# Two-byte edge keys and new column cuts in a relational graph network on one core

## The chip, the cores and the metric

The kernel runs on one NeuronCore of a Trainium2 chip. The metric is the device time of one execution in microseconds. Five engines work side by side, each with its own queue in order: TensorE (matrix products, PE in the profile, its weight loads PEld), VectorE (DVE), ScalarE (ACT), GpSimd (POOL), and SyncE (SP), which here issues the loads. They wait for each other on semaphores.

## What is computed

1250 nodes with 768 features, 40000 edges of three types. The features are normalised and cut at zero, a 128-wide embedding of the node's type is put beside them, and three graph convolutions follow, of 896, 768 and 768 outputs; the input is added at the end:

```python
def rgcn_conv(h, src, dst, edge_type, w_rel, w_root, bias):
    xw = jnp.einsum('nd,rde->rne', h, w_rel)
    msg = xw[edge_type, src]
    count = jax.ops.segment_sum(onehot, dst, num_segments=num_nodes)
    inv = jnp.where(count > 0, 1.0 / jnp.maximum(count, 1.0), 0.0)
    msg = msg * inv[dst, edge_type][:, None]
    agg = jax.ops.segment_sum(msg, dst, num_segments=num_nodes)
    return agg + h @ w_root + bias

h = jnp.maximum(_layernorm(x, axis=-1), 0.0)
h = jnp.concatenate([h, node_emb[node_type]], axis=-1)
h = jax.nn.relu(rgcn_conv(h, ..., w_rel1, w_root1, b1))
h = jax.nn.relu(rgcn_conv(h, ..., w_rel2, w_root2, b2))
h = jax.nn.relu(rgcn_conv(h, ..., w_rel3, w_root3, b3))
return x + h
```

The edges are sorted by their target node.

## The kernel before

Instead of gathering messages edge by edge, the kernel builds a matrix of counts once: `counts[source, relation, target]`, in half precision, how many edges of a relation lead from a source to a target. The sum over edges is then a matrix product with it, for each layer and each block of 128 output columns.

*Preparation (to about 87 us).* VectorE works out four keys per edge (line 643 on): the column of the one-hot row in its window of 12 targets, relation and source tile; the source's row in its tile; and two more for edges whose target lies beyond the window. TensorE turns them (line 1070), ScalarE copies them out of PSUM into `keys_t`, in single precision (line 456), then zeroes the counts (line 462) and takes the square root for the norms (line 466). Normalised features are turned into `h_a`, split into a high and a low half-precision part. All products of the kernel are made of three passes: high by high, high by low, low by high.

*Counting (87 to 281 us).* 160 groups of 250 edges, in 40 rounds of four. For each group, two one-hot rows of 360 columns per edge half: VectorE makes seven of eight by comparing `iota_h` with a key (`hot_rows`, line 778), ScalarE the eighth from its distance to the key. The 128-wide source rows are made by GpSimd (line 445) and ScalarE (line 517). Two matmuls (line 1097) count a group, and VectorE adds the result into its window of the counts (line 784). Between the groups TensorE already does messages and root products of the first two blocks, three matmuls at a time. A loop for edges beyond the window (line 912 on) runs only where there are any.

*Blocks (from 300 us).* Seven, six and six blocks, for each of them: messages (line 1140), ten node tiles by 384 columns for three relations; the root product (line 1159), which streams the activations `h_in` over all 1250 node columns; and the gather (line 1195), which streams the rows of `counts`, three relations by ten tiles by two halves, over all 1250 columns. Root product and gather cut the 1250 columns into three chunks (`CHUNKS`), each into a PSUM bank of 512 columns of its own. The node degrees are made once in the same chunks (line 1320). VectorE scales and adds a relation chunk by chunk (lines 965 and 972), ScalarE takes the root product (line 563). For the first block of layer 0, and the second, the order is other: their messages and root products lie in the count, their gathers behind it. Layer 0 has six full feature tiles and one of embeddings (lines 1168 and 1186), layer 1 has seven, layer 2 six, so a block's root product has 54, 63 or 54 matmuls.

A row of `counts` is padded to 1264 columns (2528 bytes), a row of `h_in` is 1250 columns (2500 bytes).

Of the kernel before, what the change touches and what calls it, by code (L numbers as in the profile page):

```python
# [46 lines left out]
BLOCKS = sum(T)  # L47


CHUNKS = ((0, 417), (417, 417), (834, 416))  # L50
CHUNK = 417
BANK = 512

H0_CHUNKS = tuple((c, min(BANK, N - c)) for c in range(0, N, BANK))
# [2 lines left out]
SUB = 125  # L57
SUBS = 2
GROUPS = EDGES // (SUB * SUBS)
# [47 lines left out]
F16 = mybir.dt.float16  # L107
BF16 = mybir.dt.bfloat16
I32 = mybir.dt.int32
ALU = mybir.AluOpType  # L110
ACT = mybir.ActivationFunctionType
# [64 lines left out]
def gnn_kernel(nc, x, src, dst, edge_type, node_type, node_emb,  # L176
# [5 lines left out]
    with ExitStack() as ctx:  # L182
        def sb(name, shape, dt):
            return ctx.enter_context(nc.sbuf_tensor(name, shape, dt))

        def sem(name):
            return ctx.enter_context(nc.semaphore(name))
# [15 lines left out]
        zero = sb("zero", [P, 1], F32)  # L203
        part = sb("part", [P, CHUNK], F32)
        ident = sb("ident", [P, P], F32)
# [16 lines left out]
        flat_i = inv[:].rearrange("p r n -> p (r n)")  # L222
# [44 lines left out]
        ring_src = flat_ih[:, RING * SUBS * WIN_COLS:RING * SUBS * (WIN_COLS + P)].rearrange(  # L267
            "p (s u c) -> p s u c", s=RING, u=SUBS)
        used = RING * SUBS * (WIN_COLS + P) // 2
        keys_t = flat_i[0:SUB, used:used + 4 * SUBS * GROUPS].rearrange("p (a u g) -> p a u g", a=4, u=SUBS)  # L270
        used += 4 * SUBS * GROUPS
        iota_h = flat_i[:, used:used + WIN_COLS // 2].bitcast(F16)
        used += WIN_COLS // 2
        row_i = flat_i[0:1, used:used + GROUPS].bitcast(I32)
# [14 lines left out]
        trio = ctx.enter_context(nc.psum_tensor("trio", [P, 2, 3, BANK], F32))  # L289
# [3 lines left out]
        keys_made, keys_turned, keys_kept = sem("keys_made"), sem("keys_turned"), sem("keys_kept")  # L293
# [158 lines left out]
        def _(act):  # L452

            for a in range(4):
                act.wait_ge(keys_turned, a + 1)
                nc.scalar.activation(keys_t[:, a], trio[0:SUB, a % 2, a // 2, 0:SUBS * GROUPS].rearrange(
                    "p (u g) -> p u g", u=SUBS), ACT.Copy).then_inc(keys_kept, 1)

            act.wait_ge(consts_made, 7)
            for j in range(0, NODE_TILES, ZERO_TILES):  # L460
# [98 lines left out]
            def take_root(l, g, to, from_set=ROOT_SET):  # L559

                act.wait_ge(root_ready, g + 1)
                for c, (c0, cw) in enumerate(CHUNKS):
                    last = nc.scalar.activation(to[:, c0:c0 + cw], trio[:, from_set, c, 0:cw], ACT.Identity,
# [68 lines left out]
        def _(dve):  # L632
            steps = Steps(dve, dve_step)
            then = steps.then
            V = nc.vector
# [138 lines left out]
            def hot_rows(g, slot):  # L774

                dve.wait_ge(group_counted, g + RING_CREDIT - RING + 1)
                for u in range(SUBS - (slot in ACT_SLOTS)):
                    ins = V.tensor_scalar(ring_main[0:SUB, slot, u, :], iota_h[0:SUB, :],  # L778
                                          keys_t[:, 0, u, bass.ds(g, 1)], None, ALU.is_equal)
                ins.then_inc(main_hot, 1)  # L780

            def add_window(bank, first):
                view = counts[:, :, :, bass.ds(first, WIN)]
                return V.tensor_tensor(view, view, trio[:, 1, bank, 0:WIN_COLS].rearrange(  # L784
                    "p (j r d) -> p j r d", j=NODE_TILES, r=RELS), ALU.add)

            def first_of(g, groups=1):

                return nc.values_load_multi_w_load_instructions(
                    row_i[0:1, bass.ds(g, groups)], engines=(mybir.EngineType.DVE,), min_val=0, max_val=N - 1,  # L790
                    skip_runtime_bounds_check_because="minima of dst, whose values number the N nodes")[1]
# [78 lines left out]
            def count_rounds(it, rounds=1, between=None):  # L870

                firsts = first_of(it * RING, rounds * RING)
                for n in range(rounds):
                    for slot in range(RING):
                        g = (it + n) * RING + slot
                        add_group(g, slot % 2, firsts[n * RING + slot])
                        hot_rows(g + RING, slot)
                    if between is not None:
                        between(n)
# [6 lines left out]
            for slot in range(RING):  # L886
                hot_rows(slot, slot)
# [25 lines left out]
            with dve.If(most > 0):  # L913
                dve.wait_ge(group_added, GROUPS + BANK_CREDIT)
                far_steps = Steps(dve, far_step)
                with dve.Fori(0, GROUPS) as g:
                    first = first_of(g)[0]
                    with dve.Fori(1, most + 1) as s:
                        v = dve.snap(g * most + s)

                        start = dve.snap((first + s * WIN) % (LAST_WIN + 1))
                        shift, rel, inside, key = far[:, 0:1], far[:, 1:3], far[:, 3:5], far[:, 5:7]
                        far_steps.base, far_steps.count = (v - 1) * FAR_STEPS, 0
                        fthen = far_steps.then
                        fthen(V.tensor_scalar(shift, iota_h[0:SUB, bass.ds(s, 1)], float(WIN), None, ALU.mult))
                        fthen(V.tensor_scalar(rel, keys_t[:, 3, :, bass.ds(g, 1)].rearrange("p u g -> p (u g)"),
                                              shift, None, ALU.subtract))
                        fthen(V.tensor_scalar(inside, rel, 0.0, None, ALU.is_ge))
                        fthen(V.tensor_tensor(key, keys_t[:, 2, :, bass.ds(g, 1)].rearrange("p u g -> p (u g)"),
                                              rel, ALU.add))  # L930
                        fthen(V.tensor_tensor(key, key, inside, ALU.mult))
                        fthen(V.scalar_tensor_tensor(out=key, in0=rel, scalar=float(WIN), in1=key,
                                                     op0=ALU.is_lt, op1=ALU.mult))
                        fthen(V.tensor_scalar(key, key, -1.0, None, ALU.add))
                        for u in range(SUBS):
                            V.tensor_scalar(ring_main[0:SUB, 0, u, :], iota_h[0:SUB, :], key[:, u:u + 1],
                                            None, ALU.is_equal)
                            ins = V.tensor_scalar(ring_src[0:SUB, 0, u, :], iota_h[0:SUB, 0:P],
                                                  keys_t[:, 1, u, bass.ds(g, 1)], None, ALU.is_equal)
                        ins.then_inc(far_hot, 1)  # L940
                        dve.wait_ge(far_counted, v)
                        add_window(0, start).then_inc(far_added, 1)
                        dve.wait_ge(far_added, v)
# [5 lines left out]
            for r in range(RELS):  # L949
                dve.wait_ge(degrees_ready, r + 1)  # L950
                for c, (c0, cw) in enumerate(CHUNKS):
                    ins = V.tensor_scalar(inv[:, r, c0:c0 + cw], trio[:, r % 2, c, 0:cw], 1.0, None, ALU.max)  # L952
# [7 lines left out]
            def add_relation(l, g, r, to, flip):  # L960

                dve.wait_ge(rel_ready, RELS * g + r + 1)
                for c, (c0, cw) in enumerate(CHUNKS):
                    nth = 9 * g + 3 * r + c
# [83 lines left out]
        def _(pe):  # L1048
# [106 lines left out]
            def root_pass(l, k, n, first, final, to_set):  # L1155

                pw, ph = ((0, 0), (0, 1), (1, 0))[n]
                for c, (c0, cw) in enumerate(CHUNKS):
                    last = M.matmul(trio[:, to_set, c, 0:cw],  # L1159
# [5 lines left out]
            def root_embeddings(g, to_set):  # L1165
                pe.wait_ge(emb_split, g + 1)
                for c, (c0, cw) in enumerate(CHUNKS):
                    last = M.matmul(trio[:, to_set, c, 0:cw], emb_w[0:EMB_ROWS, RELS * P:MATS * P],
# [22 lines left out]
            def gather_tile(msgs, r, slot, j, rows, start, stop):  # L1191

                for pm in range(2):
                    for c, (c0, cw) in enumerate(CHUNKS):
                        last = M.matmul(trio[:, slot, c, 0:cw],  # L1195
# [166 lines left out]
```

## Time and profile before

| | us |
|---|---|
| median of three runs | 1656.19 (1655.89 to 1656.49) |
| the profiled execution | 1655.89 |
| its span, first to last instruction | 1654.0 |
| TensorE busy | 1537.3 (93%) |
| VectorE busy | 754.6 (46%) |
| ScalarE busy | 415.4 (25%) |
| GpSimd busy | 160.2 (10%) |
| mean granted clock of TensorE | 0.972 |

Busy time is the union of an engine's instructions. A matmul's recorded length overlaps the next one's (a mean of 339 ns for the gather's), so the pace of a series is read from the time that the whole series takes, divided by its count.

### The profile page before, as it was taken

How to read it: one execution, taken by the hardware profiler on the slowest of the kernel's cores; microseconds unless marked ns; L12 is line 12 of the kernel's file. 1: busy time of each engine (PE TensorE's matmuls, PEld its weight loads, DVE VectorE, ACT ScalarE, POOL GpSimd, SP SyncE). 2: the span in 40 equal slices, each digit the busy share in tenths (PEclk: the TensorE clock that was granted, in tenths of full speed). 3: DMA queues.
4: the chain of work that ended last, by engine and by line, in shares of the span. 5: the costliest groups of instructions: out<-in, count | busy, mean ns of one | idle time of the engine just before them, and what ended most of it. 6: DMA issues, size and time to landing. Idle time of an engine off the chain costs nothing.

```text
span 1654.0 us, 28583 instructions
## 1 busy us (share of the span) xinstructions
PE 1537.3 (93%) x8768; PEld 862.3 (52%) x8768; DVE 754.6 (46%) x1326; ACT 415.4 (25%) x742; POOL 160.2 (10%) x420
## 2 busy tenths in 40 slices
PE   1369698999999999999999999999999999999997
PEld 1224253555555555555565656555555655556564
DVE  6879797862434333334434242433333242333323
ACT  5678787012021202111111202020211112011110
POOL 2077776000000000000000000000000000000000
PEclk9669799999999999999999999999999999999998
DMA  6611110011120202020211111020301011020100
GB/s 227 214 39 46 39 39 7 0 38 45 38 63 20 64 18 82 19 63 20 64 31 52 44 38 60 23 63 19 96 3 54 16 54 44 25 69 0 44 15 16
DMA packets 96250, 79.07 MB, mean 48 GB/s; under 512 B 4194, under 2 KB 84720, under 8 KB 96216
## 3 DMA queue, kind: packets, MB, share of 16 engines
q1 hardware_dynamic: 88536, 74.80, 14.5%
q10 hardware_dynamic: 7680, 3.84, 0.8%
q8 instruction: 18, 0.29, 0.1%
q14 instruction: 16, 0.13, 0.0%
HBM read 74.79 MB, written 3.84 MB: 48 GB/s over the span
## 4 chain that ended last, share of the span: by engine, by line
PE 82%; POOL 8%; issue 6%; DVE 2%; ACT 1%; POOLq 0%; DMA 0%; DVEq 0%; SPq 0%
PE trio L1195 37%; PE pair L1140 33%; PE trio L1159 11%; POOL inv L445 5%; POOL inv L444 1%; ACT counts L462 1%; POOL h_b L323 1%; POOL inv L438 1%; DVE inv L956 0%; PE trio L1237 0%; PE trio L1320 0%; POOL inv L436 0%; PE pair L1186 0%; PE trio L1070 0%; DVE counts L784 0%
## 5 line engine op out<-in xcount | busy, mean ns | idle before, releaser
L1195 PE MATMUL trio<-counts,msg 128*128 (+2 forms) x3240 | 579.4, 339 | 0.5 <-DVE inv L952 0.5
L1195 PEld LDWEIGHTS trio<-counts,msg 128*128 (+2 forms) x3240 | 314.5, 97 | 262.0 <-issue 1.8
L1140 PE MATMUL pair<-w_split,h_a 128*128 128x384 f16 (+1 forms) x2340 | 401.0, 327 | 0.0
L1140 PEld LDWEIGHTS pair<-w_split,h_a 128*128 (+2 forms) x2340 | 230.9, 100 | 149.5 <-issue 10.8
L862 DVE SCALAR_TENSOR_TENSOR msg<-pair,sc,msg 128x384 f16<-128x384 f32 (+2 forms) x180 | 111.0, 617 | 430.4 <-ACT msg L551 428.6
L551 ACT ACTIVATE msg<-pair,sc 128x384 f16<-128x384 f32 (+2 forms) x180 | 104.6, 581 | 622.1 <-PE pair L1140 622.1
L965 DVE SCALAR_TENSOR_TENSOR part<-trio,sc,inv 128x417 f32<-128x417 f32 x171 | 111.5, 652 | 303.2 <-PE trio L1195 299.1
L1140 PE MATMUL pair<-w_split,h_b 128*128 128x384 f16 (+1 forms) x1260 | 205.7, 326 | 0.0
L1140 PEld LDWEIGHTS pair<-w_split,h_b 128*128 (+2 forms) x1260 | 126.6, 100 | 78.5
L1159 PE MATMUL trio<-h_a,w_split 128*128 128x417 f16 (+2 forms) x702 | 132.7, 340 | 0.0
L848 DVE SCALAR_TENSOR_TENSOR w_split<-w_raw,sc,w_split 128x2048 f16<-128x2048 f32 (+2 forms) x38 | 76.1, 2002 | 96.2 <-ACT w_split L492 94.6
L1097 PE MATMUL trio<-inv 125*128 125x360 f16 x320 | 79.0, 342 | 42.9 <-POOL inv L445 25.6
L445 POOL TENSOR_SCALAR inv<-inv 125x128 f16<-125x128 f16 x160 | 105.3, 658 | 0.0
L492 ACT ACTIVATE w_split<-w_raw,sc 128x2048 f16<-128x2048 f32 (+2 forms) x38 | 65.4, 1721 | 137.4 <-DMA w_raw<-in_L_gnn_w_root_dram 131.8
L972 DVE TENSOR_TENSOR acc<-acc,part 128x417 f32<-128x417 f32 x162 | 96.3, 594 | 6.4
L423 POOL PARTITION_ALL_REDUCE over_all<-local x6 | 2.2, 366 | 982.9 <-DVE local L808 973.7
L1159 PEld LDWEIGHTS trio<-h_a,w_split 128*128 128x128 f16 (+1 forms) x702 | 67.9, 97 | 55.5 <-issue 2.1
L784 DVE TENSOR_TENSOR counts<-counts,trio 128x360 f32 x160 | 84.3, 527 | 17.0 <-PE trio L1097 15.9
L778 DVE TENSOR_SCALAR inv<-inv 125x360 f16<-125x360 f16 x280 | 81.7, 327 | 0.0
L1097 PEld LDWEIGHTS trio<-inv 125*128 125x128 f16 x320 | 24.5, 99 | 87.1 <-POOL inv L445 48.3
L1159 PE MATMUL trio<-h_b,w_split 128*128 128x417 f16 x378 | 68.3, 340 | 0.0
L517 ACT ACTIVATE inv<-part,one 125x128 f16<-125x128 f16 x160 | 56.2, 389 | 12.6 <-PE trio L1097 12.4
(142 smaller groups left out, 707.7 us busy)
## 6 DMA issues: line engine op xcount, KB each, us to landing
w_raw<-in_L_gnn_w_rel_dram SPq DMA_DIRECT2D x39, 384.0 KB, 3.3
w_raw<-in_L_gnn_w_rel_dram SPq DMA_DIRECT2D x57, 256.0 KB, 3.3
w_raw<-in_L_gnn_w_rel_dram SPq DMA_DIRECT2D x39, 192.0 KB, 2.7
msg<-in_L_gnn_w_rel_dram SPq DMA_DIRECT2D x12, 448.0 KB, 5.4
w_raw<-in_L_gnn_w_root_dram SPq DMA_DIRECT2D x13, 384.0 KB, 3.8
w_raw<-in_L_gnn_w_root_dram SPq DMA_DIRECT2D x19, 256.0 KB, 4.6
w_split<-in_L_gnn_w_rel_dram SPq DMA_DIRECT2D x9, 448.0 KB, 5.4
h_b<-in_x_dram SPq DMA_DIRECT2D x6, 576.0 KB
```

The costliest lines, as they stand in the source:

```text
L445: pool.tensor_scalar(ring_src[0:SUB, slot, 0, :], iota_h[0:SUB, 0:P], ring_keys[:, slot:slot + 1], None, ALU.is_equal).then_inc(src_hot, 1)
L551: nc.scalar.activation(msgs[0][0:rows, bass.ds(j, 1), :].rearrange("p j e -> p (j e)"), pair[0:rows, bank, 0:RELS * P], ACT.Copy, scale=sc ...
L778: ins = V.tensor_scalar(ring_main[0:SUB, slot, u, :], iota_h[0:SUB, :], keys_t[:, 0, u, bass.ds(g, 1)], None, ALU.is_equal)
L784: return V.tensor_tensor(view, view, trio[:, 1, bank, 0:WIN_COLS].rearrange("p (j r d) -> p j r d", j=NODE_TILES, r=RELS), ALU.add)
L848: V.scalar_tensor_tensor(out=to[:, :, 1].rearrange("p k m e -> p k (m e)"), in0=raw.rearrange("p (k e) -> p k e", k=ks), scalar=c_(l, W_SC ...
L862: V.scalar_tensor_tensor(out=lo, in0=pair[0:rows, bank, 0:RELS * P], scalar=c_(l, M_SCALE)[0:rows], in1=hi, op0=ALU.mult, op1=ALU.subtract ...
L965: V.scalar_tensor_tensor(out=part[:, 0:cw], in0=trio[:, (r + 1 + flip) % 2, c, 0:cw], scalar=c_(l, REL_BACK), in1=inv[:, r, c0:c0 + cw], o ...
L972: V.tensor_tensor(to[:, c0:c0 + cw], to[:, c0:c0 + cw], part[:, 0:cw], ALU.add).then_inc(rel_added, 1)
L1097: ins = M.matmul(trio[:, 1, bank, 0:WIN_COLS], ring_src[0:SUB, slot, u, :], ring_main[0:SUB, slot, u, :], start=(u == 0), stop=(u == SUBS ...
L1140: last = M.matmul(pair[0:rows, bank, 0:RELS * P], stationary, moving, start=(i == 0), stop=(i == len(passes) - 1))
L1159: last = M.matmul(trio[:, to_set, c, 0:cw], w_split[:, bass.ds(k, 1), pw, RELS, :].rearrange("p k e -> p (k e)"), h_in[l][:, ph, bass.ds(k ...
L1195: last = M.matmul(trio[:, slot, c, 0:cw], msgs[pm][0:rows, bass.ds(j, 1), r * P:(r + 1) * P].rearrange("p j e -> p (j e)"), counts[0:rows, ...
```

## The change

The three chunks of node columns become 416, 416 and 418 wide. A second store of keys, `keys_h`, is kept in half precision in the place that the four single-precision keys took; single precision is kept for the first two keys alone, which ScalarE and GpSimd go on reading. ScalarE therefore makes six copies instead of four. VectorE's comparisons read the half-precision keys as their scalar operand.

```diff
-CHUNKS = ((0, 417), (417, 417), (834, 416))
-CHUNK = 417
+CHUNKS = ((0, 416), (416, 416), (832, 418))
+CHUNK = 418
...
-        keys_t = flat_i[0:SUB, used:used + 4 * SUBS * GROUPS].rearrange("p (a u g) -> p a u g", a=4, u=SUBS)
-        used += 4 * SUBS * GROUPS
+        keys_t = flat_i[0:SUB, used:used + 2 * SUBS * GROUPS].rearrange("p (a u g) -> p a u g", a=2, u=SUBS)
+        used += 2 * SUBS * GROUPS
+        keys_h = flat_i[0:SUB, used:used + 2 * SUBS * GROUPS].bitcast(F16).rearrange("p (a u g) -> p a u g", a=4, u=SUBS)
+        used += 2 * SUBS * GROUPS
...
             for a in range(4):
                 act.wait_ge(keys_turned, a + 1)
-                nc.scalar.activation(keys_t[:, a], trio[0:SUB, a % 2, a // 2, 0:SUBS * GROUPS].rearrange(
-                    "p (u g) -> p u g", u=SUBS), ACT.Copy).then_inc(keys_kept, 1)
+                turned = trio[0:SUB, a % 2, a // 2, 0:SUBS * GROUPS].rearrange("p (u g) -> p u g", u=SUBS)
+                if a < 2:
+                    nc.scalar.activation(keys_t[:, a], turned, ACT.Copy)
+                nc.scalar.activation(keys_h[:, a], turned, ACT.Copy).then_inc(keys_kept, 1)
...
                     ins = V.tensor_scalar(ring_main[0:SUB, slot, u, :], iota_h[0:SUB, :],
-                                          keys_t[:, 0, u, bass.ds(g, 1)], None, ALU.is_equal)
+                                          keys_h[:, 0, u, bass.ds(g, 1)], None, ALU.is_equal)
```

In the loop for far edges the same replacement of `keys_t` by `keys_h` stands at three more places.

## Rows read from the trace of the kernel before

**Rows 1.** Busy time by stretch; instructions in brackets, then granted clock, DMA share, GB/s.

```profile
core 0: us, PE busy (x) PEld busy (x) DVE busy (x) ACT busy (x) POOL busy (x), PEclk, DMA share, GB/s
0.00:87.00 87.00, 18.95 (x86) 16.62 (x86) 63.19 (x166) 56.66 (x52) 12.59 (x18) 0.81 0.60 210
87.00:281.00 194.00, 157.19 (x820) 74.06 (x820) 168.42 (x463) 153.19 (x418) 146.15 (x399) 0.89 0.12 36
300.00:364.00 64.00, 64.00 (x360) 34.92 (x360) 43.64 (x40) 4.71 (x3) 0.00 (x0) 1.00 0.08 25
760.00:1218.00 458.00, 458.00 (x2683) 264.76 (x2681) 172.12 (x217) 73.89 (x96) 0.43 (x2) 1.00 0.15 46
```

**Rows 2.** Waits of TensorE: line and releaser, us in total, times, longest.

```profile
PE trio L1237 <- DVE acc L1010: 4.9, 1, 4.9
...
PE trio L1195 <- DVE inv L952: 0.5, 1, 0.5
```

**Rows 3.** Waits of all engines from 300 to 1640 us, longest first.

```profile
ACT msg L551 <- PE pair L1140: 614.6, 170, 23.5
...
DVE part L965 <- PE trio L1195: 292.4, 55, 18.6
```

**Rows 4.** The chain of waits from 87 to 281 us, by line.

```profile
by line: POOL inv L445 40.1%; issue 32.4%; POOL inv L444 12.2%; POOL inv L438 4.6%; POOL inv L436 2.3%; DVE counts L784 1.9%; DVE inv L778 1.1%; PE trio L1097 1.0%; POOLq L436 1.0%; POOLq L433 1.0%; POOLq L442 0.8%; POOLq L437 0.7%; DVEq L7
```

**Rows 5.** The chain from 700 to 830 us: start, length, line, matmuls in it.

```profile
713.44 32.13 PE trio L1195 x180
745.58 11.23 PE trio L1159 x63
756.80 34.12 PE pair L1140 x210
790.93 32.02 PE trio L1195 x180
```

**Rows 6.** Two pieces of the same chain, at the degrees and in the last block.

```profile
290.43 7.97 DVE inv L956
...
1608.66 32.04 PE trio L1195 x180
```

**Rows 7.** Gathering and root matmuls, single lines: least, median, greatest ns; first and last start.

```profile
L1195 PE MATMUL trio<-counts,msg x3240: 337/339/351, 300.0 to 1640.3; 128*128 x153, 128*128 128x417 f16 x13, 98*128 98x417 f16 x12, 98*128 98x416 f16 x7
L1195 PE MATMUL trio<-counts,h_b x180: 337/339/343, 332.0 to 363.9; 128*128 x144, 128*128 128x417 f16 x12, 98*128 98x417 f16 x12, 128*128 128x416 f16 x6
L1159 PE MATMUL trio<-h_a,w_split x702: 337/340/350, 156.5 to 1608.3; 128*128 128x417 f16 x103, 128*128 128x416 f16 x51, 128*128 x22
L1159 PE MATMUL trio<-h_b,w_split x378: 337/340/343, 745.4 to 1143.4; 128*128 128x417 f16 x126, 128*128 128x416 f16 x63
```

**Rows 8.** VectorE's tensor_scalar lines, in the same columns.

```profile
L778 DVE TENSOR_SCALAR inv<-inv x280: 289/306/902, 83.7 to 277.7; 125x360 f16<-125x360 f16 x140
L661 DVE TENSOR_SCALAR h_a<-h_a x1: 416/416/416, 10.7 to 10.7; 80x500 f32<-80x500 f32 x1
L1010 DVE TENSOR_SCALAR acc<-acc x6: 801/802/814, 1287.8 to 1644.7; 128x1250 f32<-128x1250 f32 x6
L648 DVE TENSOR_SCALAR h_a<-h_a x2: 340/344/347, 6.8 to 7.1; 80x250 f32<-80x250 int32 x2
L999 DVE TENSOR_SCALAR acc<-acc,sc x12: 872/872/873, 336.2 to 1213.9; 128x1250 f32<-128x1250 f32 x12
```

**Rows 9.** ScalarE in order of time from 11.2 to 15.3 us; idle before in brackets.

```profile
12.37 0.44 ACT L456 ACTIVATE inv<-trio 125x320 f32<-125x320 f32 x1 [10.29 <-PE trio L1070]
13.21 0.44 ACT L456 ACTIVATE inv<-trio 125x320 f32<-125x320 f32 x1 [0.40 <-PE trio L1070]
...
14.89 0.44 ACT L456 ACTIVATE inv<-trio 125x320 f32<-125x320 f32 x1 [0.40 <-PE trio L1070]
15.22 3.35 ACT L462 ACTIVATE counts<-zero 128x3792 f32<-128x3792 f32 x1
```

**Rows 10.** The chain from 10 to 46 us, one piece.

```profile
15.32 16.25 ACT counts L462 x5
```

More of the change, by code:

```diff
@@ L925, in _ @@
                         fthen(V.tensor_scalar(shift, iota_h[0:SUB, bass.ds(s, 1)], float(WIN), None, ALU.mult))
-                        fthen(V.tensor_scalar(rel, keys_t[:, 3, :, bass.ds(g, 1)].rearrange("p u g -> p (u g)"),
+                        fthen(V.tensor_scalar(rel, keys_h[:, 3, :, bass.ds(g, 1)].rearrange("p u g -> p (u g)"),
                                               shift, None, ALU.subtract))
                         fthen(V.tensor_scalar(inside, rel, 0.0, None, ALU.is_ge))
-                        fthen(V.tensor_tensor(key, keys_t[:, 2, :, bass.ds(g, 1)].rearrange("p u g -> p (u g)"),
+                        fthen(V.tensor_tensor(key, keys_h[:, 2, :, bass.ds(g, 1)].rearrange("p u g -> p (u g)"),
                                               rel, ALU.add))
@@ L938, in _ @@
                             ins = V.tensor_scalar(ring_src[0:SUB, 0, u, :], iota_h[0:SUB, 0:P],
-                                                  keys_t[:, 1, u, bass.ds(g, 1)], None, ALU.is_equal)
+                                                  keys_h[:, 1, u, bass.ds(g, 1)], None, ALU.is_equal)
                         ins.then_inc(far_hot, 1)
```

## The prediction

> **What bounds the kernel now.** I read the table of stretches first, then TensorE's waits, then the chain of waits, and last the single lines. The stretches [rows 1] part the run in three: 87 us of preparation, 194 us in which edges are counted (TensorE busy 157.2, VectorE 168.4, ScalarE 153.2, GpSimd 146.2: no engine alone sets the pace), and from 300 us on TensorE without a gap: 64.00 of 64.00 us, 458.00 of 458.00, at a granted clock of 1.00 (its level of 2.4 GHz). "Busy" can flatter TensorE, since ends of matmuls are modelled; so I looked for what it waits for. Of the eleven rows in the list of its waits only two lie behind the count [rows 2]: 0.5 us for the degrees at its start, 4.9 us at the very end. The reverse is large: VectorE waits 292.4 us for gathering matmuls [rows 3]. So whatever each matmul of the last 1350 us costs or saves arrives at the end in full, and what VectorE or ScalarE do there costs nothing.
>
> In the counting stage the chain stands on GpSimd's source rows (40.1%) and on "issue" (32.4%); VectorE's one-hot rows carry 1.1%, its additions to the counts 1.9% [rows 4].
>
> **Edit 1, the chunks.** All 1250 node columns stay in three matmuls; only the cuts move. The piece to price is therefore the difference between 417, 417, 416 and 416, 416, 418.
> First the floor. 210 message matmuls of 384 columns follow each other in 34.12 us [rows 5], 162.5 ns each; 384 columns at 2.4 GHz are 160.0 ns, so one matmul costs its columns plus 2.5 ns. Three matmuls over 1250 columns would then cost 520.8 + 7.5 = 528.3 ns.
> What they do cost: a gather of 180 matmuls (60 such threes) takes 32.02 to 32.13 us [rows 5, 6]; I take 32.04, 534.0 ns per three. The root product, another moving operand and another stationary one, takes 11.23 us for 63, 534.8 ns per three [rows 5]. So the 417-wide lines carry about 6 ns per three that the 384-wide line lacks, on two unrelated operands. What sets the lines apart is their cuts: columns are two bytes wide, 417 is odd, so the second chunk begins and the first two end in the middle of a 4-byte word; 384 does neither. In the new cuts all lengths are even and the chunks begin 832 and 1664 bytes into the row, multiples of 32.
> I assume that this is the cause. For the gather, whose rows of counts are 2528 bytes apart (again a multiple of 32), I count the whole excess as gone: 32.04 - 60 x 0.5283 = 0.34 us per gather, times 19 blocks (the 3240 + 180 gathering matmuls of [rows 7], 180 per block) = 6.5 us. For the root product the rows of the activations are 2500 bytes apart and stay off the 32-byte grid, so all three chunks of most rows now begin off it. That this matters little is suggested by its 534.8 against the gather's 534.0. Its excess is 11.23 - 21 x 0.5283 = 0.135 us per 63; of its 702 + 378 matmuls [rows 7], 108 run inside the count of the first two blocks (54 in each, by the code), which leaves 324 threes, 15.4 times 63, or 2.1 us. The bounds are 0 and 2.1; I take the middle, 1.05. The degrees (30 matmuls for each relation) I leave out: all but the first 30 lie beside a reciprocal of 7.97 us [rows 6].
> The saving reaches the end, because nothing else is close: the weight halves, the message splits and the additions are work of engines that wait for TensorE [rows 3].
> On VectorE and ScalarE the same cuts only move two columns between instructions, three per relation as before: nothing.
>
> **Edit 2, the keys.** It changes the scalar operand of VectorE's one-hot rows from four bytes to two. Is there something to gain? The rows run 280 times at a median of 306 ns [rows 8]. Two tensor_scalar lines without a scalar column give VectorE's rate at four bytes: 500 elements 416 ns, 1250 elements 802 ns, so 0.515 ns per element and 159 ns fixed. Two with a scalar column: 250 elements 344 ns, 1250 elements 872 ns, so 0.528 and 212 fixed [rows 8]. A row of 360 at that rate would be 212 + 190 = 402 ns; at half of it 212 + 95 = 307. The row is at 306: it already runs at twice the four-byte rate, with the four-byte scalar. What is left of the scalar operand is its fixed 212 - 159 = 53 ns. No row shows a two-byte scalar column; by these rows its price lies between -53 ns (free) and +95 ns (the fast rate lost), and I take 0, because the row's rate shows that the scalar's width did not decide it.
> The Trainium skill ("DVE: scalar operands, raw-bit mode, write accounting and state across instructions", section 1) says that a bf16 scale column costs what an fp32 one costs; no run here shows it yet, and the sum by it would be the same as mine.
> ScalarE gets two more copies out of PSUM at the start. The four copies there are 0.44 us each and wait 0.40 us each for the next transpose [rows 9]; the next instruction may begin 0.33 us after a copy begins (14.89 to 15.22). An extra copy behind the first and behind the second thus fits into 0.84 us between two transposes; the fourth copy, which releases the zeroing of the counts, begins at 14.89 as before. Nothing. Without that cover it would be 0.66 us, and that would lie on the path: the zeroing is 16.25 us of the chain [rows 10], and by the code the square root of the norms stands behind it in ScalarE's queue. VectorE's wait for four and GpSimd's for two kept keys are raised by the later copy of each pair, inside the same cover. The loop for far edges has no row in this trace, so its edits cost nothing.
>
> **Sum.** The profiled execution took 1655.89 us (span 1654.0 and 1.9 around it), 0.30 below the median of the three runs. 1655.89 - 6.5 - 1.05 = 1648.3; on the median's scale 1648.6. With the root product's bounds 1647.6 to 1649.7.
>
> **The rivals.**
> A. The excess does not come from the cuts but from what both lines share and messages lack: three PSUM banks in turn. For it: no row here shows an even length other than 384 in a long series. Then nothing changes: 1656.2.
> The Trainium skill ("TensorE: Matmul & The Clock Gate", Part 1, on the gap of 56 ns) says that warm matmuls follow each other in N / 2.4 GHz plus about 2.5 ns; the 384-wide line agrees (162.5), the 417-wide line does not (178.0 against 176.2). By that rule any cut costs the same and this rival holds.
> B. The columns are read in units larger than a word, so a length that isn't a multiple of 16 pays. 416 = 26 x 16 is free, 417 and 418 are not: two of three chunks paid before, one of three after. Half of the excess stays: 8.6 / 2 = 4.3 at most with the root product, 3.3 without, 3.7 taken: 1652.5.
> C, slower: the two-byte scalar costs the one-hot rows their fast rate. 95 ns x 280 = 26.6 us of VectorE in a stage where it idles 194.0 - 168.4 = 25.6 us [rows 1]. It decides once a row grows by more than its share of that idle time that is usable; at 91 ns a row all of it is gone. Between 1 and 26.6 us arrive; the middle, 14, less edit 1: 1662.6. Against it: the rate shown above, and the chain's 1.1%.
> D. The two-byte scalar is cheaper: up to 53 x 280 = 15 us of VectorE, of which little arrives, since GpSimd's rows head the chain [rows 4]; a quarter, 4 us: 1644.8.
>
> **How the numbers follow.** My forecast 0.48, A 0.17, B 0.17, C 0.10, D 0.08. Predicted is the forecast's own time, 1648.6. The range from 1643 to 1657 takes in the forecast with its bounds, A, B and most of D, and leaves out C. A measurement of this kernel can tell about 0.2% (3.3 us) from no change, so the line lies at 1652.9. Faster: the forecast, D and half of B, which lies on the line, 0.65. Same: A and the other half of B, 0.25. Slower: C, 0.10.
>
> **What would show it.** Right: in the chain, 180 gathering matmuls in about 31.7 us in place of 32.0 to 32.1 and 63 root matmuls in 11.1 to 11.2, the message line unchanged at 34.12 for 210; the one-hot row still at about 306 ns and the end of the count at 281 us to within a microsecond; the zeroing of the counts still beginning at 15.2. Wrong: gathers still at 32.0 (A) or at 31.87 (B); a one-hot row near 400 ns (C) or 250 (D) with the end of the count moved; a later start of the zeroing. Most of all the forecast hangs on reading an odd cut as the cause of 2 ns per matmul, which no row of this trace separates from the length itself.

## The result, and the profile after

| | before | after |
|---|---|---|
| median, both measured together (six executions each) | 1656.18 us | 1649.71 us |
| ratio | | 0.9962, interval 0.995 to 0.9974 |
| profiled execution / its span | 1655.89 / 1654.0 | 1649.22 / 1647.3 |
| start of the degrees (the count is over) | 281.40 | 281.40 |
| from there to the end of the span | 1372.6 | 1365.9 |
| TensorE / VectorE busy | 1537.3 / 754.6 | 1530.5 / 754.1 |

The kernel is faster by 6.5 us on the medians; 1648.6 was predicted. Medians and ratios of this document rest on fast executions alone; only two executions were slow, both of the run e11 below (2355.41 and 4158.26 us). The two profiled executions part only behind the count, so all of the 6.7 us of span can be read in the chain of waits. First two pieces of the chain of the kernel before which are not among the rows shown so far (start, length, engine and line, matmuls in it):

```profile
281.40 7.38 PE trio L1320 x30
...
299.98 64.23 PE trio L1195 x360
```

The same chain of the kernel after, from 281 to 365, from 711 to 820 and at the last block (lines have moved by 4: gather L1199, root product L1163, messages L1144, degrees L1324):

```profile
281.40 7.39 PE trio L1324 x30
...
290.43 7.97 DVE inv L960
...
299.98 63.58 PE trio L1199 x360
...
711.36 31.82 PE trio L1199 x180
743.18 11.19 PE trio L1163 x63
754.37 34.12 PE pair L1144 x210
788.49 31.71 PE trio L1199 x180
...
1592.74 9.58 PE trio L1163 x54
1602.32 31.73 PE trio L1199 x180
```

Against [rows 5, 6] each gather is 0.31 us shorter (32.13 to 31.82, 32.02 to 31.71, 32.04 to 31.73), the double one behind the count 0.65; the root product only 0.04 per series of 63 (11.23 to 11.19); the messages keep 34.12 to the hundredth. In all the 17 single gathers lose 5.3 us and the double one 0.65, together 6.0; the 17 root series behind the count lose 0.02 to 0.04 each, 0.6 in all: 6.6 of the 6.7 us.

VectorE's one-hot row in the kernel after (least, median, greatest ns; first and last start):

```profile
L782 DVE TENSOR_SCALAR inv<-inv x280: 292/309/898, 83.8 to 277.7; 125x360 f16<-125x360 f16 x140
```

309 ns at the median against 306 in [rows 8]: 3 ns more a row in this execution, and the count's end does not show it. ScalarE in order of time at the copies of the keys (idle before in brackets):

```profile
12.29 0.44 ACT L460 ACTIVATE inv<-trio 125x320 f32<-125x320 f32 x1 [10.21 <-PE trio L1074]
12.62 0.43 ACT L461 ACTIVATE inv<-trio 125x320 f16<-125x320 f32 x1
13.13 0.44 ACT L460 ACTIVATE inv<-trio 125x320 f32<-125x320 f32 x1
13.46 0.94 ACT L461 ACTIVATE inv<-trio 125x320 f16<-125x320 f32 x2
14.81 0.44 ACT L461 ACTIVATE inv<-trio 125x320 f16<-125x320 f32 x1 [0.40 <-PE trio L1074]
15.14 3.35 ACT L466 ACTIVATE counts<-zero 128x3792 f32<-128x3792 f32 x1
```

The two new copies lie where ScalarE idled for 0.40 us twice in [rows 9]; the zeroing of the counts begins at 15.14, not later than its 15.22 there.

### The profile page after: what moved, and what is told of

It reads as the page before. It is cut to its first block, busy times and chain, and to the rows that moved or that the text cites. A ratio compares the mean times of both kernels' runs of the same rounds, so it can differ in the third digit from the quotient of the medians.

```text
span 1647.3 us, 28585 instructions
## 1 busy us (share of the span) xinstructions
PE 1530.5 (93%) x8768; PEld 863.9 (52%) x8768; DVE 754.1 (46%) x1326; ACT 416.0 (25%) x744; POOL 159.8 (10%) x420
## 4 chain that ended last, share of the span: by engine, by line
PE 82%; POOL 8%; issue 6%; DVE 2%; ACT 1%; POOLq 0%; DMA 0%; DVEq 0%; SPq 0%
PE trio L1199 37%; PE pair L1144 33%; PE trio L1163 11%; POOL inv L447 5%; POOL inv L446 1%; ACT counts L466 1%; POOL h_b L325 1%; POOL inv L440 1%; DVE inv L960 0%; PE trio L1241 0%; PE trio L1324 0%; POOL inv L438 0%; PE pair L1190 0%; PE trio L1074 0%; DVE counts L788 0%
## 5 line engine op out<-in xcount | busy, mean ns | idle before, releaser
L1199 PE MATMUL trio<-counts,msg 128*128 (+2 forms) x3240 | 573.8, 339 | 0.6 <-DVE inv L956 0.6
L1199 PEld LDWEIGHTS trio<-counts,msg 128*128 (+2 forms) x3240 | 316.2, 98 | 254.6 <-issue 1.9
L1144 PE MATMUL pair<-w_split,h_a 128*128 128x384 f16 (+1 forms) x2340 | 401.0, 327 | 0.0
L1144 PEld LDWEIGHTS pair<-w_split,h_a 128*128 (+2 forms) x2340 | 231.0, 101 | 149.4 <-issue 10.8
L969 DVE SCALAR_TENSOR_TENSOR part<-trio,sc,inv 128x416 f32<-128x416 f32 x171 | 111.4, 651 | 298.3 <-PE trio L1199 294.2
L1144 PE MATMUL pair<-w_split,h_b 128*128 128x384 f16 (+1 forms) x1260 | 205.7, 326 | 0.0
L1144 PEld LDWEIGHTS pair<-w_split,h_b 128*128 (+2 forms) x1260 | 126.5, 100 | 78.5
L1163 PE MATMUL trio<-h_a,w_split 128*128 128x416 f16 (+2 forms) x702 | 132.3, 339 | 0.0
L976 DVE TENSOR_TENSOR acc<-acc,part 128x416 f32<-128x416 f32 x162 | 96.1, 593 | 6.4
L1163 PEld LDWEIGHTS trio<-h_a,w_split 128*128 128x128 f16 (+1 forms) x702 | 67.7, 97 | 55.3 <-issue 2.1
L1163 PE MATMUL trio<-h_b,w_split 128*128 128x416 f16 x378 | 68.1, 339 | 0.0
```

The lines of the kernel that those rows point to most:

```text
L969: V.scalar_tensor_tensor(out=part[:, 0:cw], in0=trio[:, (r + 1 + flip) % 2, c, 0:cw], scalar=c_(l, REL_BACK), in1=inv[:, r, c0:c0 + cw], o ...
L976: V.tensor_tensor(to[:, c0:c0 + cw], to[:, c0:c0 + cw], part[:, 0:cw], ALU.add).then_inc(rel_added, 1)
L1144: last = M.matmul(pair[0:rows, bank, 0:RELS * P], stationary, moving, start=(i == 0), stop=(i == len(passes) - 1))
L1163: last = M.matmul(trio[:, to_set, c, 0:cw], w_split[:, bass.ds(k, 1), pw, RELS, :].rearrange("p k e -> p (k e)"), h_in[l][:, ph, bass.ds(k ...
L1199: last = M.matmul(trio[:, slot, c, 0:cw], msgs[pm][0:rows, bass.ds(j, 1), r * P:(r + 1) * P].rearrange("p j e -> p (j e)"), counts[0:rows, ...
```

## The experiments

The forecast's cause was an assumption: odd cuts, in the middle of a 4-byte word. Three theories were set against each other as the runs came in. A matmul "pays" when it takes longer than its columns at 2.4 GHz plus the 2.5 ns of the message line; a seam is the byte of a row at which one chunk ends and the next begins.
ODD: a matmul over an odd number of columns pays.
START: a matmul pays whose columns begin off a grid of 16 or 32 bytes in the row.
SHARE (formed only after the first seven runs): a matmul pays if it begins in the same 16 bytes in which the matmul ahead of it ended. For chunks issued in order that means a seam off the 16-byte grid.

The totals of single executions scatter by a microsecond or two, and this table shows where: the start of the degrees, the end of the count, lies anywhere from 279.5 to 283.6 us. The gathers, root products and messages behind it repeat to 0.02 us in kernels with the same cuts and order; only the first 30 degree matmuls, just behind the start of the degrees, vary from 7.31 to 7.72 us. So the verdicts rest on the pieces of the chain (the gather that begins near 790 us, and the last root product ahead of it) and on the time from the degrees to the end, which is the span less the start of the degrees.

| run | cuts streamed | span | degrees start | degrees to end | root x63 | gather x180 |
|---|---|---|---|---|---|---|
| before | 417, 417, 416 | 1654.0 | 281.40 | 1372.6 | 11.23 | 32.02 |
| after | 416, 416, 418 | 1647.3 | 281.40 | 1365.9 | 11.19 | 31.71 |
| e1 cuts only | 416, 416, 418 | 1648.4 | 282.24 | 1366.2 | 11.18 | 31.71 |
| e2 keys only | 417, 417, 416 | 1652.9 | 280.37 | 1372.5 | 11.23 | 32.02 |
| e3 odd, on the grid | 417, 417, 418 (two read twice) | 1656.6 | 282.35 | 1374.3 | 11.25 | 32.08 |
| e4 even, off the grid | 418, 416, 416 | 1651.8 | 280.50 | 1371.3 | 11.20 | 31.99 |
| e5 16-byte grid | 424, 416, 410 | 1648.4 | 282.14 | 1366.3 | 11.19 | 31.71 |
| e6 rows of 2528 bytes | 416, 416, 418 | 1647.0 | 282.69 | 1364.3 | 11.10 | 31.71 |
| e7 rows of 2512 bytes | 416, 416, 418 | 1645.3 | 280.71 | 1364.6 | 11.10 | 31.71 |
| e8 even, off the grid, other order | 418, 416, 416 | 1648.5 | 283.57 | 1364.9 | 11.10 | 31.71 |
| e9 old cuts, other order | 417, 416, 417 | 1650.1 | 283.09 | 1367.0 | 11.13 | 31.80 |
| e10 even, on the grid, overlapping | 418, 418, 418 | 1653.4 | 279.47 | 1373.9 | 11.25 | 32.08 |
| e11 new cuts, other order | 416, 418, 416 | 1646.6 | 281.69 | 1364.9 | 11.10 | 31.71 |
| e12 8-byte grid | 420, 416, 414 | 1653.3 | 281.61 | 1371.7 | 11.20 | 31.99 |

**The two halves of the change, each alone.** The cuts on the kernel before:

```diff
-CHUNKS = ((0, 417), (417, 417), (834, 416))
-CHUNK = 417
+CHUNKS = ((0, 416), (416, 416), (832, 418))
+CHUNK = 418
```

> Only the chunks are changed (416, 416, 418); the keys stay in single precision. My theory, that all of the gain is TensorE's: 1649.7 us, a gather of 180 matmuls in 31.7 us, the count's end at 281.4 us as in both kernels. If the half-precision keys bring part of the gain, the time lies between 1650 and 1656 by that part.

The median is 1650.43 us, ratio 0.9959, interval 0.9945 to 0.9972: what the whole change gives. The chain of this run:

```profile
744.35 11.18 PE trio L1159 x63
755.53 34.12 PE pair L1140 x210
789.66 31.71 PE trio L1195 x180
```

The keys alone, that is, the changed kernel with the old cuts put back:

```diff
-CHUNKS = ((0, 416), (416, 416), (832, 418))
-CHUNK = 418
+CHUNKS = ((0, 417), (417, 417), (834, 416))
+CHUNK = 417
```

> Only the keys are changed; the chunks are 417, 417, 416 again. My theory: nothing, 1656.2 us, the one-hot rows at 306 to 309 ns. If a two-byte scalar were dearer (95 ns a row) the count would end 1 to 27 us later, if cheaper (53 ns) up to 15 us earlier.

The median is 1656.12 us, ratio 0.9996, interval 0.9987 to 1.0005: nothing. Its one-hot row, and from its chain the end of the count and a gather:

```profile
L782 DVE TENSOR_SCALAR inv<-inv x280: 290/305/903, 82.8 to 276.7; 125x360 f16<-125x360 f16 x140
```

```profile
280.37 7.31 PE trio L1324 x30
...
789.84 32.02 PE trio L1199 x180
```

305 ns with the two-byte key, so even the 3 ns above belong to the execution. The keys bring nothing that can be seen; the rest is about the cuts.

**Odd length or beginning?** In the old cuts both come together. First odd lengths that all begin on the 32-byte grid:

```diff
+STREAMS = ((0, 417), (416, 417), (832, 418))
...
-                for c, (c0, cw) in enumerate(CHUNKS):
+                for c, (c0, cw) in enumerate(STREAMS):
```

(in gather, root product and degrees; VectorE and ScalarE go on reading 416, 416 and 418 columns).

> The changed kernel, but TensorE's matmuls stream 417, 417 and 418 columns from the starts 0, 416 and 832; the extra column of the first two is left in PSUM and read by nobody. So lengths are odd and starts are multiples of 32 bytes in the counts. Theory START (a moving operand that begins off a multiple of 32 bytes pays): a gather stays at 60 x (1252 / 2.4 + 7.5) = 31.75 us. Theory ODD (an odd length pays, as in my prediction's wording): back to 32.0 us, 63 root matmuls at 11.23.

```profile
758.57 34.12 PE pair L1145 x210
792.70 32.08 PE trio L1200 x180
```

32.08: two columns more per three are 60 x 2 / 2.4 = 0.05 us, and the rest, 32.03, is the old price. That spoke for ODD and against START. Then the reverse, even lengths off the grid (the second chunk begins at byte 836, the third at 1668):

```diff
-CHUNKS = ((0, 416), (416, 416), (832, 418))
+CHUNKS = ((0, 418), (418, 416), (834, 416))
```

> The changed kernel with chunks of 418, 416 and 416: all lengths even, starts at 0, 836 and 1668 bytes, whole 4-byte words but no multiples of 16 or 32. START: a gather back to 32.0 us, the total near 1655. ODD: a gather at 31.7 us, the total at 1649.7.

```profile
744.32 11.20 PE trio L1163 x63
755.51 34.12 PE pair L1144 x210
789.64 31.99 PE trio L1199 x180
```

31.99, nine tenths of the old price, with no odd length anywhere. ODD alone can't make that, START alone can't make e3. In the next run the cuts are multiples of 16 bytes (848 and 1680), neither of them one of 32:

```diff
-CHUNKS = ((0, 416), (416, 416), (832, 418))
-CHUNK = 418
+CHUNKS = ((0, 424), (424, 416), (840, 410))
+CHUNK = 424
```

> The changed kernel with chunks of 424, 416 and 410: starts at 0, 848 and 1680 bytes, multiples of 16 but not of 32. If the moving operand pays off a multiple of 32 bytes: a gather at 32.0 us. If a multiple of 16 is enough, or if only odd cuts pay: 31.7 us.

```profile
744.26 11.19 PE trio L1163 x63
755.45 34.12 PE pair L1144 x210
789.57 31.71 PE trio L1199 x180
```

Free, at lengths of 424 and 410.

**The root product.** Its rows of 2500 bytes shift the chunks from row to row. Rows padded to 2528 bytes (a multiple of 32), and to 2512 (of 16 alone), on the kernel after:

```diff
+H_PAD = 1264
...
-        h_a = sb("h_a", [P, 2, 7, N], F16)
-        h_b = sb("h_b", [P, 2, 7, N], F16)
+        h_a = sb("h_a", [P, 2, 7, H_PAD], F16)
+        h_b = sb("h_b", [P, 2, 7, H_PAD], F16)
...
```

> The changed kernel with the rows of the activations padded from 1250 to 1264 columns (2528 bytes, a multiple of 32), as the rows of the counts are. Theory START: the root product loses the rest of its excess, 63 matmuls in 21 x 0.5283 = 11.1 us instead of 11.19, about 1.4 us in all: 1648.3 us, faster than both kernels; gathers and messages unchanged. Theory ODD: the root product's rest has another cause, 11.19 us and 1649.7.

The second of the two differs from the first in the width alone:

```diff
-H_PAD = 1264
+H_PAD = 1256
```

> The same with rows of 1256 columns (2512 bytes): every row begins on a multiple of 16, every second one on a multiple of 32. START with 32 bytes: 63 root matmuls midway, about 11.14 us. START with 16 bytes: 11.1. ODD: 11.19.

With 2528 bytes the median is 1649.84 us (1648.3 was expected), ratio 0.9958, interval 0.9944 to 0.9971. Chain of that run, then of the one with 2512:

```profile
744.29 11.10 PE trio L1164 x63
```

```profile
742.09 11.10 PE trio L1164 x63
```

11.10 us for 63: 528.6 ns per three, the floor of 528.3 that the prediction worked out from the messages. So the root product's excess does hang on its rows, and the change left two thirds of it (0.09 of 0.13 us) where it was. The total can't show it: the 1.3 to 1.6 us from the degrees to the end lie inside the scatter of the count.

**The seam.** What do e3 (odd, on the grid: pays), e4 (even, off the grid: pays) and e5 (free) have in common? In e3 the first chunk ends at byte 834 and the second begins at 832; in e4 one ends and the next begins at 836. Where a matmul pays, it begins inside the 16 bytes in which the one ahead ended. That is SHARE, and it can be taken away without touching a cut, by the order in which the three matmuls of a row are issued:

```diff
-CHUNKS = ((0, 416), (416, 416), (832, 418))
+CHUNKS = ((0, 418), (418, 416), (834, 416))
+STREAMS = tuple((c, CHUNKS[c]) for c in (0, 2, 1))
...
-                for c, (c0, cw) in enumerate(CHUNKS):
+                for c, (c0, cw) in STREAMS:
```

> The cuts of the run with even lengths off the grid (418, 416, 416; the second and third chunk begin 836 and 1668 bytes into the row), but the three matmuls of each row are issued in the order first, third, second chunk, in gather, root product and degrees. Three theories are left. ODD: an odd length pays. START: a matmul whose columns begin off a multiple of 16 bytes pays. SHARE: a matmul pays if it begins in the 16 bytes in which the matmul ahead of it ended, that is, if it goes on where the other stopped and the cut isn't on the grid. START: nothing changes against that run, 180 gathering matmuls in 31.99 to 32.00 us, about 1371 us from the start of the degrees to the end. SHARE: no matmul begins where the one ahead of it ended any more, so the gather is at 31.71 to 31.73 and 63 root matmuls at 11.10 instead of 11.20; about 1364.5 us from the degrees to the end. ODD, which that run's 31.99 already speaks against, would give 31.7 as well, but leave the root product as it was.

```profile
745.28 11.10 PE trio L1164 x63
756.38 34.12 PE pair L1145 x210
790.50 31.71 PE trio L1200 x180
```

Same cuts as e4, same bytes read, another order: the gather falls from 31.99 to 31.71, the root product from 11.20 to 11.10. START falls here. The other way round, with even lengths that begin on the grid and overlap by two columns:

```diff
+STREAMS = tuple(enumerate(((0, 418), (416, 418), (832, 418))))
...
-                for c, (c0, cw) in enumerate(CHUNKS):
+                for c, (c0, cw) in STREAMS:
```

> The changed kernel, but its matmuls stream 418, 418 and 418 columns from 0, 416 and 832: each chunk begins on the 32-byte grid and has an even length, and the first two read two columns more than their chunk, which are then read again by the next (and left unused in PSUM). 1252 columns instead of 1250 cost 60 x 2 / 2.4 = 50 ns more per gather. ODD and START: 180 gathering matmuls in 31.75 to 31.78 us. SHARE: the second and third chunk begin in the 16 bytes in which the one ahead ended, as in the run with odd lengths on the grid: 32.05 to 32.1 us.

```profile
744.14 11.25 PE trio L1164 x63
755.39 34.12 PE pair L1145 x210
789.51 32.08 PE trio L1200 x180
```

Three times 418 are 1254 columns, four more than 1250 and not two as the expectation counted, so 60 x 4 / 2.4 = 0.10 us of the 32.08 are columns, and ODD and START should have given 31.8. The chunks are neither odd nor off the grid, and yet 31.98 is left without those columns, within 0.01 us of e4. ODD and START both fall as the cause. Last the size of the unit: seams at bytes 840 and 1672, multiples of 8:

```diff
-CHUNKS = ((0, 416), (416, 416), (832, 418))
-CHUNK = 418
+CHUNKS = ((0, 420), (420, 416), (836, 414))
+CHUNK = 420
```

> The changed kernel with the cuts 420, 416 and 414: the second and third chunk begin 840 and 1672 bytes into the row, multiples of 8 bytes and not of 16, in the order first, second, third. SHARE with a unit of 16 bytes: each of them begins in the unit in which the one ahead of it ended, 180 gathering matmuls in 31.99 to 32.04 us. With a unit of 8 bytes or less: 31.71.

```profile
745.72 11.20 PE trio L1163 x63
756.91 34.13 PE pair L1144 x210
791.04 31.99 PE trio L1199 x180
```

Seams at a multiple of 8 bytes pay, at a multiple of 16 (e5) they are free. The price of a seam, from a gather with its two seams per three against the free 31.71: 0.28 / 120 = 2.3 ns in e4 and e12, (32.08 - 0.10 - 31.71) / 120 = 2.25 ns in e10, all with even lengths. With odd lengths (32.02 - 31.71) / 120 = 2.6 ns in the kernel before and (32.08 - 0.05 - 31.71) / 120 = 2.7 ns in e3.

**The order as a change of its own.** On the kernel before, with its cuts and its four-byte keys:

```diff
+STREAMS = tuple((c, CHUNKS[c]) for c in (0, 2, 1))
...
-                for c, (c0, cw) in enumerate(CHUNKS):
+                for c, (c0, cw) in STREAMS:
```

> The kernel before with its odd cuts (417, 417, 416) and its keys in single precision; only the order of the three matmuls of a row is changed to first, third, second chunk. ODD and START: nothing, 180 gathering matmuls in 32.0 us, 63 root matmuls in 11.23, ratio to the kernel before 1.000. SHARE: gathers at 31.7, root product at 11.10, the blocks about 8 us shorter, ratio 0.995: more than the change itself gives, with its cuts left out.

```profile
745.31 11.13 PE trio L1160 x63
756.45 34.12 PE pair L1141 x210
790.57 31.80 PE trio L1196 x180
```

The median is 1651.56 us, ratio 0.9966, interval 0.9954 to 0.9978: most of the change's gain, with the odd cuts left in. It is less than expected (0.995): the gather stops at 31.80, 0.09 above the floor, 0.09 / 120 = 0.75 ns for each matmul of 417 columns. So odd cuts do cost something without a shared seam, but less than a third of the 2.6 ns that ODD needed. What in them costs it is open in part. In e3 and e10 lengths of 417 and 418, from the same starts, take the same 32.08 us: there an odd length costs what the next even one does, one column more, 0.42 ns at 2.4 GHz. That would be 0.05 of the 0.09 us; the rest may belong to the chunk that begins in the middle of a word, at byte 834, which no run parts from the length. The same order on the kernel after:

```diff
+STREAMS = tuple((c, CHUNKS[c]) for c in (0, 2, 1))
...
-                for c, (c0, cw) in enumerate(CHUNKS):
+                for c, (c0, cw) in STREAMS:
```

> The changed kernel with the three matmuls of each row in the order first, third, second chunk. SHARE (a matmul pays if it begins in the 16 bytes in which the one ahead of it ended): the gathers have no such seam already and stay at 31.71 to 31.73 us per 180; the root product, whose rows of 2500 bytes put the cuts off the grid, loses its seams: 63 in 11.10 instead of 11.19, about 1.5 us in all; about 1364.5 us from the degrees to the end, ratio to the kernel before 0.995 to 0.9955, the lowest of all versions beside the one with padded rows. If the root product's excess came from where its rows begin, and not from the seam: 11.19 as in the changed kernel, 1366 us.

```profile
743.35 11.10 PE trio L1164 x63
754.45 34.12 PE pair L1145 x210
788.58 31.71 PE trio L1200 x180
```

The median is 1648.4 us, ratio 0.9955, interval 0.994 to 0.997. Gather and root product are at the floor. Rows of 2500 bytes are thus no burden by themselves: only their seams were. And since the gathers take 31.71 in this order as in the other, the order of the three PSUM banks, which changes with that of the chunks, is not what e8 and e9 gained by. From the degrees to the end it takes 1364.9 us against the changed kernel's 1365.9; on the totals that 1 us can't be told apart from the 0.9962 of the change.

## Why the prediction came out as it did

**What bounds the kernel: right.** All of the gain of TensorE behind the count arrived at the end (6.6 of 6.7 us), and nothing else came late.

**Gathers: size nearly right, cause wrong.** 6.5 us were forecast, 6.0 came. 0.34 per gather had been counted down to a floor of 31.70; the gathers went to 31.71 to 31.73 and to 31.82, as those of before range up to 32.13, so 0.31 to 0.32 is the difference of like with like. The step that failed is "I assume that this is the cause": odd lengths, chunks that begin or end in the middle of a 4-byte word. (The reading behind it has a slip: the second old chunk ends at byte 1668, a whole word, so only the seam at 834 cuts one.) Cuts at whole words (e4) and at 8 bytes (e12) keep nine tenths of the price; odd cuts in another order (e9) lose 0.22 of the 0.31 us. What the new cuts do is to put the two seams of a row on multiples of 16 bytes. That the size held was luck: the new cuts, by the assumed rule free of odd words, are free of shared 16 bytes as well; cuts at 418 and 834 (e4) keep to whole words too, and gained 1.3 us from the degrees to the end (1372.6 to 1371.3) instead of 6.7.

**Root product: the step that missed in size.** 1.05 us were forecast, 0.6 came (0.04 per series of 63 instead of 0.07). The reason given, that rows off the 32-byte grid matter "little" since 534.8 stands beside 534.0, was no evidence: in the kernel before, gather and root product both paid at nearly every seam, so their likeness says nothing of what is left once one of them stops. What is left, 0.09 per 63, are the seams in the unpadded rows: it goes when the rows are padded (e6, e7) and also when the order changes (e11). The seam's price accounts for it. Each row begins 4 bytes further into the 16 than the one ahead, so with the new cuts about three of four passes over a row still have both seams in shared 16 bytes, some 31 seams of 42, and by the code four or five passes begin, one row further, at the very byte where the pass ahead ended. About 36 x 2.3 ns = 0.08 us on 11.10 is an estimate of 11.18; 11.19 was measured. The bounds of 0 and 2.1 us held it.

**Keys: right.** 0 forecast, ratio 0.9996 alone (0.9987 to 1.0005). The row's rate had already shown that the scalar's width did not decide it; 305 to 309 ns against 306. The Trainium skill's statement ("DVE: scalar operands, raw-bit mode, write accounting and state across instructions", section 1) that a bf16 scale column costs what an fp32 one costs agrees with these rows, as far as their fp16 column stands for a bf16 one.

**ScalarE's copies: right**, hidden where the forecast put them: zeroing at 15.14 after 15.22.

**The rivals.** A, three PSUM banks in turn: falls: the changed kernel's gathers go through the same three banks in turn, at the floor. The Trainium skill's N / 2.4 GHz plus about 2.5 ns ("TensorE: Matmul & The Clock Gate", Part 1) agrees with the gathers of even lengths without shared seams (60 x 528.3 = 31.70, measured 31.71), not with odd ones (31.80 in e9); where a seam lies in shared 16 bytes the measurement decides, 2.3 to 2.7 ns more per matmul. B, lengths that are no multiple of 16: falls, 418, 424 and 410 columns are free. Its premise, a unit larger than a word, came nearer to what the runs show than the forecast's own. C and D, the two-byte scalar slower or cheaper: fall with e2.

## What to carry to other kernels

Where a row is streamed through TensorE in several chunks, look at the seam: cut it at a multiple of 16 bytes, row pitch included, or issue the chunks so that none begins where the one ahead stopped. The order needs no other cuts and no padding. All of this was measured with half-precision chunks of 410 to 424 columns at 2.4 GHz. To see 2 ns per matmul, divide the length of a whole series in the chain by its count and hold it against a plain series in the same trace; and when two lines show the same excess, that says nothing of what either keeps when the cause goes from one.

## What the runs showed of the hardware

Unexpected was that a matmul's price depends on which bytes the matmul ahead of it ended on: the same three matmuls, over the same columns, take 31.99 us in the order first, second, third (e4) and 31.71 in the order first, third, second (e8). The unit is 16 bytes per partition: seams at 832 (the kernel after) and 848 bytes (e5) are free, at 834 (the kernel before), 836 (e4) and 840 (e12) not. Each shared seam costs 2.3 ns between even lengths and 2.6 to 2.7 with odd ones. Odd cuts cost 0.75 ns per matmul of 417 columns even without a shared seam (e9). Why the shared 16 bytes cost this stays open; every matmul in these series has a weight load of its own (360 and 360 from 300 to 364 us in [rows 1]), so a seam without one was not tried.
